# Tile 3 of a gated feed-forward kernel made with seven products of quarters, and its B factors loaded compactly

**Trace summary.** The page is one execution under the profiler, slowest core; times in us unless marked ns, Lnnn a source line. Parts: engine busy times, 40 slices in busy tenths (PEclk is TensorE's granted clock), DMA queues, the critical chain, the costliest instruction groups (busy, mean ns, idle before and its releaser), DMA issues.

```text
span 222.2 us, 2899 instructions
## 1 busy us (share of the span) xinstructions
PE 218.2 (98%) x1076; PEld 185.0 (83%) x1076; DVE 160.4 (72%) x235; ACT 106.6 (48%) x159; POOL 44.9 (20%) x46
## 2 busy tenths in 40 slices
PE   7999999999999999999999999999999999999995
PEld 7889988888878888888888888888888888888884
DVE  3977897999898888888888656766251579308674
ACT  4871876868463737373736353755311534204000
POOL 3287778200000000000000060002994000000000
PEclk9999999999999999999999999999999999999999
DMA  6978557980002011020200081590621100007616
GB/s 206 388 227 248 159 165 200 259 195 5 3 0 65 30 46 52 10 85 5 91 3 0 0 266 44 146 348 3 212 97 56 62 0 0 3 0 208 264 61 222
DMA packets 9276, 24.62 MB, mean 111 GB/s; under 512 B 1520, under 2 KB 2416, under 8 KB 9136
## 3 DMA queue, kind: packets, MB, share of 16 engines
q1 hardware_dynamic: 7216, 18.36, 24.7%
q0 software_dynamic: 1616, 5.83, 9.5%
q10 hardware_dynamic: 432, 0.27, 0.4%
HBM read 22.36 MB, written 2.10 MB: 110 GB/s over the span
## 4 chain that ended last, share of the span: by engine, by line
PE 95%; DVE 3%; ACT 1%; issue 0%; DVEq 0%
PE gate_ps L1155 17%; PE up_ps L1155 15%; PE up_ps L1224 12%; PE gate_ps L1224 12%; PE gate_ps L1086 5%; PE up_ps L1086 4%; PE td_ps L1155 3%; PE td_ps L1071 3%; PE td_ps L1112 2%; PE td_ps L1110 2%; PE td_ps L1119 2%; PE up_ps L1161 2%; PE gate_ps L1161 2%; PE gate_ps L1274 1%; PE up_ps L1071 1%; PE gate_ps L1071 1%
## 5 line engine op out<-in xcount | busy, mean ns | idle before, releaser
L394 POOL DMA_INDIRECT wl_raw<-in_b_dn,rows x4 | 3.9, 966 | 88.5 <-PE up_ps L1161 87.5
L696 DVE SCALAR_TENSOR_TENSOR b_stack<-b_hi,lo_rows,b_raw 96x1024 fp32r<-96x1024 f32 x11 | 14.0, 1276 | 2.7 <-ACT b_hi L463 2.7
L574 ACT CAST act_hi<-silu 128x512 fp32r<-128x512 f32 x7 | 4.3, 620 | 22.1 <-DVE silu L857 22.1
L463 ACT CAST b_hi<-b_raw 96x1024 fp32r<-96x1024 f32 x11 | 11.5, 1046 | 6.1 <-DMA b_raw<-in_b_early,rows 4.7
L743 DVE TENSOR_TENSOR wd_lo<-wd_raw,wd_hi 128x1280 fp32r<-128x1280 f32 x4 | 6.5, 1623 | 8.0 <-ACT wd_hi L497 8.0
L1224 PE MATMUL up_ps<-act_hi,wd_hi 128*128 128x512 f32 x40 | 9.8, 392 | 0.0
L1224 PE MATMUL gate_ps<-act_hi,wd_hi 128*128 128x512 f32 x40 | 9.8, 390 | 0.0
L1224 PE MATMUL up_ps<-act_lo,wd_hi 128*128 128x512 f32 x40 | 9.7, 389 | 0.0
L1224 PE MATMUL gate_ps<-act_lo,wd_hi 128*128 128x512 f32 x40 | 9.7, 389 | 0.0
L673 DVE TENSOR_TENSOR q_lo<-q_raw,q_hi 128x768 fp32r<-128x768 f32 x7 | 6.7, 956 | 3.3 <-ACT q_hi L447 3.3
L1224 PEld LDWEIGHTS up_ps<-act_lo,wd_hi 128*128 128x128 f32 x40 | 7.5, 188 | 1.6
(11 more groups left out here) (322 smaller groups left out, 646.4 us busy)
## 6 DMA issues: line engine op xcount, KB each, us to landing
q_raw<-in_w_sum SPq DMA_DIRECT2D x7, 512.0 KB, 3.4
wd_raw<-in_w_dn SPq DMA_DIRECT2D x4, 640.0 KB, 4.0
x_raw<-in_x_t SPq DMA_DIRECT2D x8, 256.0 KB, 4.0
zs_in<-in_zs SPq DMA_DIRECT2D x4, 512.0 KB, 5.1
res<-in_x_t SPq DMA_DIRECT2D x8, 256.0 KB, 5.0
out_y<-res SPq DMA_DIRECT2D x7, 256.0 KB, 2.1
w_raw<-in_w_gu SPq DMA_DIRECT2D x3, 512.0 KB, 5.7
wq_int<-in_wq SPq DMA_DIRECT2D x1, 1024.0 KB, 4.8
```

The costliest lines, as they stand in the source:

```text
L394: nc.gpsimd.indirect_dma_start(out=dst, out_offset=None, in_=table, in_offset=bass.IndirectOffsetOnAxis(ap=at_row, axis=0)).then_inc(lande ...
L463: nc.scalar.copy(b_hi[0:KL], b_raw[0:KL, :, j, :]).then_inc(b_hied, 1)
L696: nc.vector.scalar_tensor_tensor(out=b_stack[0:KL, :, j, :], in0=b_hi[0:KL].bitcast(F32), scalar=lo_rows[0:KL, 0:1], in1=b_raw[0:KL, :, j, :],
```

**Starting point.**

| what | before |
|---|---|
| device time, median of 3 runs (lowest, highest) | 226.36 us (224.83, 228.68) |
| the profiled execution's own time | 225.09 us |
| its span in the profile | 222.2 us |
| PE busy | 218.2 us, 98% |
| DVE busy | 160.4 us, 72% |
| ACT busy | 106.6 us, 48% |
| share of PE in the chain that ended last | 95% |
| share of DVE in it | 3% |
| PE matmuls | 1076 |
| granted TensorE clock | 9 or more tenths in every slice |
| `b_stack` combine on DVE, 11 times | 14.0 us, 1276 ns each |

**Computes.**

```python
# x: 8 x 128 x 512, F = 1376, rank 16; A and B are picked per batch by an index
gate = lora_add(einsum('bnh,fh->bnf', x, W_gate), x, A_gate, B_gate)
up   = lora_add(einsum('bnh,fh->bnf', x, W_up),   x, A_up,   B_up)
act  = silu(gate) * up
down = lora_add(einsum('bnf,hf->bnh', act, W_down), act, A_down, B_down)
out  = x + einsum('bsi,oi->bso', down, dequantized_w) + bias
# lora_add(base, inp, A, B): base + (inp A^T) B^T * 0.5
```

**Patch.** Tile 3 is made with seven products of quarters, as tiles 4 to 10 are. B of tiles 3 to 10 is gathered once in compact form (128 partitions, a row for each pair and rank), split on ACT and DVE in two halves of four tiles, and spread into `b_stack` by 12 DMAs for each half. The queues of ACT and DVE between tile 2 and tile 4 are in a new order. In PE's queue the first tile's lo weights come ahead of the tokens' lo part for k = 0, one part of the short unit comes ahead of two adapters, and the projections of tiles 0 and 1 move into tile 3. The diff, cut (left out: semaphores, the index of buffers c1 and c3, the split of `quarters` into `quarters` and `quarter_sums`, the host's layout of B):

```diff
-SUMS = 4
+SUMS = 3
 PLAIN = 2 * SUMS
 SUM_TILES = FT - SUMS
 KL = 3 * Q
 EARLY = 3
-MID = 6
+LATE = FT - EARLY
+SPREADS = 3 * PAIRS
...
-        b_hi = at("b_hi", "act", [P, PAIRS, FT, 2 * P], F32R, early)[:, :, FM, :]
+        b_hi = at("b_hi", "adown", [P, PAIRS, 2 * P], F32R, 2 * KT * P * 4)
         sh_hi = [at(f"sh_hi{h}", "act", [P, 2, KT, 2, P], F32R, under[h]) for h in range(2)]
         sh_lo = [at("sh_lo0", "temps", [P, 2, KT, 2, P], F32R), at("sh_lo1", "act", [P, 2, KT, 2, P], F32R, under[2])]
         t_val = [at(f"t_val{h}", "act", [P, 2, HALF], F32, under[h]) for h in range(2)]
-        ad_raw = at("ad_raw", "act", [P, NB, FT, R], F32, under[3])
-        small = under[3] + NB * FT * R * 4
+        ad_raw = at("ad_raw", "act", [P, NB, FT, R], F32, under[3] + PT * 4)
+
+        late_raw = at("late_raw", "act", [P, LATE, 2 * P], F32, EARLY * PT * 4)
+        late_hi = at("late_hi", "act", [P, LATE, 2 * P], F32R, under[0] + PT * 4)
+        late_lo = at("late_lo", "act", [P, LATE, 2 * P], F32R, under[2] + PT * 4)
...
-            sp.wait_ge(b_landed[1], PAIRS * 16)
-            load_w(3)
+            sp.wait_ge(late_landed, 16)
+            load_sum_w(3)
             sp.wait_ge(sh_loed, 2)
             sp.wait_ge(ad_landed, NB * 16)
             load_sum_w(4)
-            for j in range(5, 7):
-                sp.wait_ge(w_loed, w_count(j - 3))
-                load_sum_w(j)
-            for j in range(7, FT):
+            def spread(n):
+
+                tiles = slice(EARLY + of_late(n).start, EARLY + of_late(n).stop)
+                sp.wait_ge(late_loed, n + 1)
+                for p in (2, 3, 0, 1):
+                    for i, part in enumerate((late_hi, late_hi, late_lo)):
+                        sp.dma_start(b_stack[i * Q:(i + 1) * Q, p, tiles, :].bitcast(F32),
+                                     part[p * Q:(p + 1) * Q, of_late(n), :].bitcast(F32)
+                                     ).then_inc(late_spread[n], 16)
+
+            sp.wait_ge(w_loed, w_count(2))
+            load_sum_w(5)
+            spread(0)
+            spread(1)
+            for j in range(6, FT):
...
+            gather(late_raw[:, :, :].rearrange("p j m -> p (j m)"), b_late, rows[:, PAIRS:PAIRS + 1], late_landed)
...
+            def late_part(n):
+                act.wait_ge(late_landed, 16)
+                act.wait_ge(ts_loed, 1)
+                nc.scalar.copy(late_hi[:, of_late(n), :], late_raw[:, of_late(n), :]).then_inc(late_hied, 1)
...
             for i in range(2):
                 a_part(i)
+            x_sum(1, 1)
             b_part(0)
+            t_part(0)
             b_part(1)
-            t_part(0)
             w_part(2)
             silu_part(0)
             silu_part(1)
             act_part(0)
+            late_part(0)
             act_part(1)
             t_part(1)
             b_part(2)
-
-            for u in range(2, PLAIN):
-                silu_part(u)
-                if u == 2:
-                    b_part(3)
-                if u == 3:
-                    w_part(3)
-                if u == 4:
-                    b_part(4)
-                if u == 5:
-                    quarters(SUMS)
-                if u == 6:
-                    sums(SUMS)
-                    b_part(5)
-                act_part(u)
-                if u == 3:
-                    act.wait_ge(ad_landed, NB * 16)
-                    for h in range(2):
-                        nc.scalar.copy(ad_st[:, h, :, 0, :, :], of_half(ad_raw, h)).then_inc(ad_hied, 1)
-                if u == 5:
-                    x_sum(2, 3)
-                    x_sum(1, 3)
-                if u == 6:
-                    x_sum(3, 3)
-                    x_sum(4, 4)
+            late_part(1)
+
+            x_sum(2, 3)
+            silu_part(2)
+            act_part(2)
+            silu_part(3)
+            quarters(SUMS)
+            act_part(3)
+            silu_part(4)
+            x_sum(3, 3)
+            x_sum(4, 4)
+            sums(SUMS)
+            act_part(4)
...
             for j in range(SUMS, FT):
                 if j > SUMS:
                     silu_sum(j - 1, 1)
                 first_sum(j)
-                if j + 1 < FT:
+                if j == SUMS:
+                    silu_part(PLAIN - 1)
+                    act.wait_ge(ad_landed, NB * 16)
+                    act.wait_ge(b_stacked, EARLY)
+                    for h in range(2):
+                        nc.scalar.copy(ad_st[:, h, :, 0, :, :], of_half(ad_raw, h)).then_inc(ad_hied, 1)
+                if SUMS < j < FM:
                     quarters(j + 1)
                 if j > SUMS:
                     act_sum(j - 1, 1)
                 second_sum(j)
-                if j + 2 < FT:
-                    b_part(j + 2)
-                if j + 1 < FT:
+                if j == SUMS:
+                    act_part(PLAIN - 1)
+                    quarters(j + 1)
+                if SUMS < j < FM:
                     sums(j + 1)
                 if j > SUMS:
                     silu_sum(j, 0)
                 third_sum(j)
                 if j == SUMS:
                     silu_sum(j, 0)
+                    sums(j + 1)
...
+            def late_part(n):
+                dve.wait_ge(late_hied, n + 1)
+                nc.vector.tensor_tensor(late_lo[:, of_late(n), :], late_raw[:, of_late(n), :],
+                                        late_hi[:, of_late(n), :].bitcast(F32), SUB).then_inc(late_loed, 1)
...
+            def first_part(k):
                 nc.vector.tensor_tensor(w_lo[0][:, k, :, :], w_raw[0][:, k, :, :], w_hi[0][:, k, :, :].bitcast(F32),
                                         SUB).then_inc(w_loed, 1)
-                if k == 0:
-                    number_rows()
+
+            dve.wait_ge(w0_hied, 1)
+            first_part(0)
+            x_part(0, 0)
+            number_rows()
+            for k in range(1, KT):
+                x_part(0, k)
+                dve.wait_ge(w_hied, k)
+                first_part(k)
             dve.wait_ge(mask_made, 3)
             nc.vector.tensor_copy(mask[2 * Q:P, :], mask[0:2 * Q, :]).then_inc(mask_made, 1)
             for k in range(KT):
             b11, b12, b21, b22 = x_sum_raw[1], x_sum_raw[3], x_sum_raw[4], x_sum_raw[2]
             nc.vector.tensor_tensor(b11, b12, b11, SUB).then_inc(xs_made, 1)
             nc.vector.tensor_tensor(b12, b22, b12, SUB).then_inc(xs_made, 1)
-            b_part(0)
+            dve.wait_ge(xs_made, 1)
+            nc.vector.tensor_tensor(b22, b22, b11, SUB).then_inc(xs_made, 1)
             dve.wait_ge(mask_made, 4)
             t_part(0)
+            b_part(0)
             b_part(1)
+            dve.wait_ge(xs_made, 3)
+            nc.vector.tensor_tensor(b21, b21, b22, SUB).then_inc(xs_made, 1)
             up_part(0)
             w_part(2)
             up_part(1)
             t_part(1)
+            late_part(0)
             b_part(2)
             act_part(0)
             act_part(1)
-
-            for u in range(2, PLAIN):
-                up_part(u)
-                if u == 2:
-                    b_part(3)
-                if u == 3:
-                    w_part(3)
-                if u == 4:
-                    b_part(4)
-                if u == 5:
-                    quarters(SUMS)
-                if u == 6:
-                    sums(SUMS)
-                    b_part(5)
-                act_part(u)
-                if u == 3:
-                    for h in range(2):
-                        dve.wait_ge(ad_hied, h + 1)
-                        nc.vector.tensor_tensor(ad_st[:, h, :, 1, :, :], of_half(ad_raw, h),
-                                                ad_st[:, h, :, 0, :, :].bitcast(F32), SUB).then_inc(ad_loed, 1)
-                if u == 4:
-                    dve.wait_ge(xs_made, 2)
-                    nc.vector.tensor_tensor(b22, b22, b11, SUB).then_inc(xs_made, 1)
-                if u == 5:
-                    dve.wait_ge(xs_made, 3)
-                    nc.vector.tensor_tensor(b21, b21, b22, SUB).then_inc(xs_made, 1)
-                if u == 6:
-                    x_sum(2, 1)
-                    x_sum(1, 2)
-                if u == 7:
-                    x_sum(3, 3)
-                    x_sum(4, 4)
+            x_sum(1, 1)
+            x_sum(2, 2)
+            up_part(2)
+            act_part(2)
+            up_part(3)
+            quarters(SUMS)
+            up_part(4)
+            quarter_sums(SUMS)
+            act_part(3)
+            sums(SUMS)
+            x_sum(3, 3)
+            x_sum(4, 4)
+
+            def split_a_down():
+                for h in range(2):
+                    dve.wait_ge(ad_hied, h + 1)
+                    nc.vector.tensor_tensor(ad_st[:, h, :, 1, :, :], of_half(ad_raw, h),
+                                            ad_st[:, h, :, 0, :, :].bitcast(F32), SUB).then_inc(ad_loed, 1)
...
                     add_sum(j - 1, 1)
                     act_sum(j - 1, 0)
                     times_up(j - 1, 1)
-                if j + 1 < FT:
```

(114 more changed lines are left out.)

**Predicted.** PE was taken to bound the kernel where the change acts. 226.36 us, less 1.36 for matmuls, plus about 1.3 of stalls, gave 226.3; the forecast was 226.1 us, range 224.2 to 228.6.

**After the run.** Slower: a run takes 2.2% more time than it did.

The change made the kernel slower: 230.28 us (median of 6 runs, 229.45 to 231.07) against 225.08 us for the kernel before on the same occasions (6 runs, 224.83 to 228.68). The ratio is 1.0225, 95% interval 1.0196 to 1.0253, so the loss is clear, and whether it passes 2% is not. The profiled execution took 230.5 us and its span is 228.8 us.

The account below looks back on a forecast made before the run.

Parts of the forecast that it names:

- What PE saves: In tile 3 on PE: seven products of six matmuls, 42 in place of 48, so 1.36 us less and no more.
- The amount of DVE's work: On DVE, from 18.1 us to the add releasing tile 3's last product: 37 us, ending at 55.1 with no idle time.
- DVE's idle time: On DVE up to that add: some 3.5 us idle before, mostly on ACT's casts; the new order should fill half.
- Start-up reordering removes nothing: At the kernel's start: the new order gains no time, because the chain there is PE's own.
- fed back to back: PE from tile 2's second unit (43.3 us) to tile 4's products: never short of work, only 0.2 us waiting for DVE.
- The size of PE's stall: Inside tile 3: PE asks at about 54.0 us, DVE ends later; stalls of 1 to 2.5 us, about 1.3 in the sum.
- The strongest way to the other side: In tile 3: B spread late or ACT's casts lagging, PE stalls 6 us, 231.0 us; slower by over 2% given 0.06.
- The spread of B: Spreading DMAs ahead of tile 3: 1.5 MB a half, some ten microseconds available, should land in time.
- The DVE passes that it saves: On DVE later: eight passes over B dropped, 1.2 us each, but they lie beside a full PE.

**Why the prediction was wrong.**

The prediction was 226.1 us, hardly changed, with a range up to 228.6 us; measured were 230.28 us. It started from 226.36 us for the kernel before, the median of three runs, where six gave 225.08; so it forecast 0.3 us less, and the change cost 5.2 us more.

The main cause of the slower time is that DVE (the vector engine) comes late in tile 3. Made of products of quarters, the tile needs work of DVE that the kernel before did more than a tile later, and DVE delivers it late: with the four passes for the lo parts of the token sums left out the kernel took 226.42 us in place of 230.28, and with B's first part put back ahead of t on both queues at the start as well 225.26 us, against 225.15 us for the kernel before.

**What PE saves: right by the count.** The prediction said 42 matmuls of the matmul engine (PE) for 48, 1.36 us and no more. The page shows 1070 for 1076. From tile 5 on PE's schedule is that of before, 5.7 us later.

**The amount of DVE's work: nearly right.** It counted 37 us of DVE work from 18.1 us to the add that releases the last product of tile 3. In the kernel after that add ended at about 60.5 us; the idle times that the timeline shows on the way (0.87, 1.18, 0.21, 0.69, 0.29, 0.52 and 0.69 us) sum to 4.45 us, which leaves 60.5 - 18.2 - 4.45 = 37.9 us of work. The Trainium skill, on the page "VectorE: DVE Perf Modes", section "The TRN2 errata — SBUF-src ops pay a fixed extra latency per instruction", gives (N + 151) / 0.96 ns for a float32 tensor_tensor of N columns, which is 691 ns at 512 and 1224 ns at 1024. The trace agrees: 0.68 to 0.69 us at 512 and, at 1024, 1.21 to 1.26 us.

**DVE's idle time: the first step that failed.** The prediction said that the new order would fill half of the 3.5 us in which DVE idled before. It filled nothing; 4.45 us was idle. The gap of 1.18 us ahead of the second `b_stack` is a wait for ACT that the order itself makes: ACT could not cast B's tile 1 before DVE had used `b_hi` for tile 0, which now came behind the masking of t. The two gaps of 0.69 us ahead of `act_lo` (at 43.02 and 56.53 us) are DVE's wait for ACT's cast of what DVE had just made, with no other step of DVE between the two; the first stayed at 0.69 us with the four passes for the lo parts of the token sums left out, and went when one DVE step was moved ahead of two of these passes, which put them there. That one move cut PE's wait for `s_lo`, the lo parts of the weights' sums, from 1.7 to 1.1 us and brought the start of tile 5 from 75.49 to 74.68 us.

**"Start-up reordering removes nothing": true, and it missed that it adds.** PE waited 1.3 us for `b_stack` in the plain units. With B's first part again ahead of t on both queues the kernel took 228.95 us, 1.3 us less, and 0.5 us of that wait stayed. The prediction took a PE that is fed back to back, with one wait of 0.2 us for DVE from 0 to 110 us, for a sign that order does not matter there. Such a row does not say how much margin a step has.

For tile 4 the trace of before does say it, and the prediction read past it when it had PE fed back to back up to tile 4's products: the chain that ended last in the kernel before leaves PE at 57.07 us and runs through ACT and above all DVE until 65.2 us, where PE's 0.2 us of waiting is.

```profile
57.70 0.70 DVE actf L731
...
64.57 0.61 DVE silu L842
```

DVE was already just late for tile 4, with tile 3 plain. The change asks it for the sums of tokens and a first set of weight sums a tile earlier.

**The size of PE's stall: the term that was mis-sized.** From "DVE is done at 55.1, PE asks at 54.0, plus some idle time" came stalls of 1 to 2.5 us; with half of the 3.5 us of idle time its own terms give 2.8 us, above that range and twice the 1.3 us that the sum used. PE started that product at 60.54 us, 6.5 us after 54.0: the 1.1 us that the terms had, 4.45 us of idle time of DVE, and 0.9 us more of work than counted. On PE's side, 2.1 us were lost before tile 3 began (its first product starts at 45.25 us; the tail of tile 2 ended at 43.1 us in the kernel before), 4.4 us in it, and another 0.8 us of wait with restart followed at tile 4's second stage. Less 1.36 us this is 5.9 us, near the 5.76 us by which tile 5 starts late. So the term that failed is this stall, put at about 1.3 us, and above all the idle time in it. The strongest way to the other side that the prediction named, a stall of 6 us with 231.0 us as the time, is close to what happened; slower by over 2% was given a chance of 0.06, and of its two conditions only ACT's casts applied: 3.58 of the 4.45 us are gaps that ended with a step of ACT.

**The spread of B: right, with little to spare.** The DMAs were said to land in time, with some ten microseconds for them. They were issued from 36.67 to 44.80 us, and with the median of 2.4 us to landing the last was there at about 47.2 us, an estimate; PE's first adapters on spread B ran at 48.14 us without a wait. With the start's order undone and the lo parts of the token sums left out both came earlier, the last issue at 42.73 us and the read at 46.13 us, and again about 1 us was left. With compact B alone, where tile 3 stays plain, the kernel took 225.2 us, a ratio of 0.9991 to the kernel before. The DVE passes that it saves (6.8 us) bought nothing there, as predicted, because PE was already fed.

The Trainium skill says on "Perfetto Trace Analysis", section "Optimization Strategies" under "Optimizing DMA Performance", that when the matmul engine idles waiting for others, the engines that block the critical path are the ones to optimize. The runs agree: 6.8 us less DVE work beside a full PE moved nothing, while 4.7 us less (154.1 us busy for 158.8, with the lo parts of the token sums left out) in front of a waiting PE gave 3.9 us.

**What to carry to other kernels.**

A tile moved to a cheaper algorithm brings its one-off preparation forward too. Ask, for each engine that prepares, at what time its last needed step can end when its queue runs in order, count its idle time as not going away unless each gap's releaser does, and compare with the time at which the matmul engine now asks. A deadline that moves forward by a tile can cost more than the matmuls saved: here they saved 1.36 us by the count, and the kernel lost 5.2 us all the same. A short wait for an engine at its next deadline is a warning and not a margin; follow the chain there. Put steps that free a shared buffer or release the other engine ahead of long passes that nobody waits for yet.

**What the runs showed of the hardware.**

A wait of PE costs more than its length in the table. PE's work for product 2 and its adapters ends at 48.38 us in the kernel after (the last pair starts at 48.14 and takes PE 0.24 us), and the next product starts at 50.22 us, 1.84 us later where the table has 1.7; around the wait of 0.85 us before the last product the same reading gives 1.0 us (59.28 + 0.24 to 60.54 us). The other two waits of tiles 3 and 4, 1.06 and 0.60 us, come to 1.22 and 0.77 us by it. So the four cost about 0.7 us on top. The first pair of matmuls behind such a wait also takes longer until the next starts, 0.53 to 0.58 us in place of 0.46.

The start of the kernel varies between executions by some tenths of a microsecond: the first matmul of the short unit starts at 16.34, 16.23 and 16.64 us in three of the traces whose code is the same up to there (the whole change; the start's order undone and no lo parts of the token sums; no such lo parts alone). In the one of 16.34 us PE waited 0.22 us for the DMA of `a_nat`. Marks of two traces can't be compared more finely than that without such a check; in the traces with the start's order undone and with one DVE step moved ahead of two passes this matmul starts at 16.35 and 16.37 us, so their gains of 1.2 and 0.8 us at tile 5 are not of this kind.

One trace has a stretch at the lower clock. With B's first part again ahead of t on both queues, PE had been idle for 1.73 us before the product that waits for the lo parts of the weights' sums, at 49.01 us. From 49.5 to 52.5 us the granted clock was 0.50 (1.2 GHz), and from 53 us on 1.00 (2.4 GHz) again. Five pairs of matmuls took 4.0 us from start to start where the whole change has 2.4 us, at a clock of 1.00 and behind a wait of 1.68 us. The 1.6 us were not lost at tile 5: PE's next waits, 1.06 and 0.85 us in the whole change, were nothing and 0.59 us here.
